# The first stage of a convolution, attention and expert layer: the order of its small inputs, a row subtraction by DMA, and the order of the work

**Trace summary.** One profiled execution on the slowest core, in us unless ns is written; L12 is line 12 of the kernel. 1 busy time (PEld: TensorE's weight loads), 2 busy tenths in 40 slices (PEclk: granted clock), 3 DMA queues, 4 the chain that ended last, 5 costly groups with the idle time before them and its releaser, 6 DMA issues.

```text
span 180.5 us, 2538 instructions; the slowest of 8 cores (176.5 to 180.5 us)
## 1 busy us (share of the span) xinstructions
PE 165.8 (92%) x800; PEld 133.2 (74%) x800; DVE 138.6 (77%) x264; ACT 119.1 (66%) x214; POOL 91.5 (51%) x80
## 2 busy tenths in 40 slices
PE   7999599999987999794999999989999999999981
PEld 7336388899976578673888687858888888888871
DVE  4999946899999998688269384796898587667693
ACT  3655236988455364392588387859788888888850
POOL 8317500498849977993009717642322133332193
PEclk9999756999999999999799999999999999999999
DMA  4999930097000062000481000000000880000001
GB/s 64 289 279 234 204 110 7 0 211 241 4 0 0 0 140 98 0 0 4 112 299 45 0 0 0 2 0 0 4 0 4 171 337 0 4 2 0 0 0 56
DMA packets 3839, 13.17 MB, mean 73 GB/s; under 512 B 509, under 2 KB 1021, under 8 KB 3570
## 3 DMA queue, kind: packets, MB, share of 16 engines
q1 hardware_dynamic: 3538, 11.54, 23.3%
q0 software_dynamic: 288, 1.48, 3.6%
HBM read 12.47 MB, written 0.54 MB: 72 GB/s over the span
## 4 chain that ended last, share of the span: by engine, by line
PE 63%; DVE 20%; issue 6%; DMA 3%; ACT 3%; POOL 3%; SPq 1%; DVEq 0%; POOLq 0%; ACTq 0%
PE ps L760 7%; PE ps L756 7%; PE ps L803 7%; PE ps L757 7%; PE ps L776 7%; PE ps L777 7%; DMA row_sb<-rows 3%; DVE ys L1250 3%; DVE pr L1240 3%; DVE yc L1250 2%; DVE pr L1235 2%; PE ps L546 2%; DVE hid_lo L1426 2%; PE ps L535 2%; PE ps L639 1%
## 5 line engine op out<-in xcount | busy, mean ns | idle before, releaser
L1426 DVE TENSOR_TENSOR hid_lo<-hid,hid_hi 128x496 fp32r<-128x496 f32 x63 | 48.1, 766 | 25.8 <-ACT hid_hi L1029 23.3
L1023 ACT ACTIVATE hid<-ps,start_sb 128x496 f32<-128x496 f32 x64 | 43.3, 676 | 22.7 <-PE ps L760 17.3
L434 POOL TENSOR_TENSOR h<-h,scaled 128x496 f32<-128x496 f32 x15 | 25.5, 1703 | 56.8 <-DVE scaled L1384 56.8
L1029 ACT ACTIVATE hid_hi<-hid 128x496 fp32r<-128x496 f32 x63 | 38.5, 610 | 0.0
L756 PE MATMUL ps<-hl,w_hi 128*128 128x496 f32 x64 | 26.6, 416 | 0.0
L760 PE MATMUL ps<-hl,w_hi 128*128 128x496 f32 x64 | 25.2, 393 | 0.9 <-DVE hl L1291 0.9
L776 PE MATMUL ps<-hid_hi,w_hi 128*128 128x496 f32 (+1 forms) x68 | 25.8, 379 | 0.0
L777 PE MATMUL ps<-hid_hi,w_lo 128*128 128x496 f32 (+1 forms) x68 | 25.7, 378 | 0.0
L757 PE MATMUL ps<-hl,w_lo 128*128 128x496 f32 x64 | 24.9, 390 | 0.0
L803 PE MATMUL ps<-hid_lo,w_hi 128*128 128x496 f32 x60 | 23.7, 396 | 0.8 <-DVE hid_lo L1426 0.8
L625 PE MATMUL ps<-inv_hl,y_hi 124*128 124x248 f32 x48 | 14.3, 298 | 1.8 <-POOL y_lo L391 1.8
(11 more groups left out here) (204 smaller groups left out, 341.2 us busy)
## 6 DMA issues: line engine op xcount, KB each, us to landing
cb<-comb_dram SPq DMA_DIRECT2D x8, 496.0 KB, 8.0
w_raw<-w SPq DMA_DIRECT2D x4, 512.0 KB, 20.1
w_raw<-w SPq DMA_DIRECT2D x2, 1024.0 KB, 8.0
inv_hl<-inv_parts POOLq DMA_DIRECT2D x1, 961.0 KB, 7.4
xt<-x_t SPq DMA_DIRECT2D x2, 375.0 KB, 6.6
out_t<-h SPq DMA_DIRECT2D x2, 248.0 KB, 5.2
lag_table<-lag_dft SPq DMA_DIRECT2D x1, 480.5 KB
fwd_hl<-fwd_parts POOLq DMA_DIRECT2D x1, 480.5 KB, 11.6
```

The lines of the kernel that those rows point to most:

```text
L434: pool.tensor_tensor(h2[t][:], h2[t][:], scaled[e % 2][:], ALU.add).then_inc(added, 1)
L1023: act.activation(hid[j % NH][:], bank[k % 2][:, 0:TOK], ACT.Relu, bias=col(C_B1 + k)).then_inc(hid_r, 1)
L1029: act.activation(hid_hi[j % NR][:], hid[j % NH][:], ACT.Copy).then_inc(hid_h, 1)
L1426: dve.tensor_tensor(hid_lo[k % NR][:], hid[j % NH][:], hid_hi[k % NR][:].bitcast(F32), ALU.subtract).then_inc(hid_l, 1)
```

**Old kernel.**

- median of 3 runs: 182.92 us (182.02 to 188.75)
- profiled execution, its span (slowest core): 180.5 us
- spans of the 8 cores: 176.5 to 180.5 us
- PE busy: 165.8 us (92%)
- DVE busy: 138.6 us (77%)
- ACT busy: 119.1 us (66%)
- POOL busy: 91.5 us (51%)
- granted TensorE clock, 0 to 20 us, 20 to 30 us: 1.00, 0.50
- DMA share, 5 to 20 us: 1.01 to 1.06 in each stretch of 5 us

**Computes.**

```python
# x (32, 375, 128); K = 128, so h has 248 positions of 128 features
tau = sigmoid((x[:, -1] @ W.T + b) / 10 - 3)            # decay of each feature
h = causal_conv(x, tau ** k / sum(tau ** k), K)          # 128 taps, 'VALID'
n = layernorm(h)
a = rpe_net(idx)                                         # idx: the 496 lags
def rpe_net(idx):                                        # small network over the lags
    g = idx @ Wp.T + bp
    for i in range(3):
        g = relu(g / (rms(g) + 1e-8)) @ Wl[i].T + bl[i]
    return relu(g / (rms(g) + 1e-8)) @ Wr.T + br
u, v = silu(n @ Wu.T + bu), silu(n @ Wv.T + bv)          # 384 columns each
h = h + (u * irfft(rfft(v) * rfft(a))) @ Wo.T + bo
n = layernorm(h)
h = h + top2_of_8_experts(n)                             # 128 -> 512 -> 128, relu
```

**Change tried.**

- The bias rows `row_sb` and the first row of the projection (`uv_first_sb`, now 8 x 96 elements and not a copy for each partition) are loaded on ACT's queue; `uv_sb` is loaded ahead of the second tile of x. The load of 384 KB of `uv_first` goes.
- Pool negates the row (768 elements), stores it to DRAM, waits, adds it to all 128 partitions of `uv_sb` with an accumulating DMA that reads the row for each partition, waits, and loads row 0 of `uv` again by a third DMA. `uv_less`, on which `uv_hi` waits, is now the end of that one. The Pool subtraction (L347) goes.
- The roots of the network are kept in PSUM, in the same bank as their input, and `n_rms` goes.
- Orders: on DVE the scale rows stand between the steps of the coefficients and of the scans, and the spreading of the first norm stands behind the sum of squares of the last layer; on ACT `norm_keep(0)` stands behind `t_rms`; on Pool `wr_hi` and `wr_lo` come ahead of the accumulating DMA and around it, and `uv_lo` waits for the first spreading; on PE several waits change places, and nine filling matmuls stand where there were three.

```diff
 def build(nc, x, start, lagw, uv, uv_first, wo, rows, w1, w2, lag_dft, fwd_parts, inv_parts, out):
     comb_dram = nc.dram_tensor("comb_dram", [T, NE * GROUPS, HALF], F32).ap()
+
+    uv_first_dram = nc.dram_tensor("uv_first_dram", [8, UV // 8], F32).ap()
     with ExitStack() as ctx:
         def sem(name):
...
         row_sb = fb("row_sb", [1, R_END])
         lagw_sb = fb("lagw_sb", [P, M_END])
         uv_sb = fb("uv_sb", [P, UV])
-        uv_first_sb = fb("uv_first_sb", [P, UV])
+        uv_first_sb = fb("uv_first_sb", [8, UV // 8])
+        uv_first_neg = fb("uv_first_neg", [8, UV // 8])
+        wr_hi = fb("wr_hi", [P, CH], F32R)[:]
+        wr_lo = fb("wr_lo", [P, CH], F32R)[:]
         iota_i = fb("iota_i", [P, GROUPS, NE], I32)
         coef = fb("coef", [P, 3, B])
         pw = fb("pw", [P, 8, B])
...
         net = ExitStack()
         n_sq = in_sbuf(net)("n_sq", [P, LAGS])
         n_relu = in_sbuf(net)("n_relu", [P, LAGS])
-        n_rms = in_sbuf(net)("n_rms", [1, LAGS])
         net.close()
         g_lo = fb("g_lo", [P, LAGS], F32R)
-        wr_hi, wr_lo = (fb(n, [P, LAGS], F32R)[:, 0:CH] for n in ("wr_hi", "wr_lo"))
+        fb("under_net", [P, LAGS])
         n_scale = [fb(f"n_scale{l}", [1, LAGS]) for l in range(2)]
         t_ss, t_rms, t_scale = (fb(n, [HALF, LQ]) for n in ("t_ss", "t_rms", "t_scale"))
         t_sq = fb("t_sq", [HALF, LQ, P])
...
         start_in, rows_in, lagw_in, wo_in = sem("start_in"), sem("rows_in"), sem("lagw_in"), sem("wo_in")
         uv_in, uv_first_in = sem("uv_in"), sem("uv_first_in")
+        uv_neg, uv_neg_out, uv_added = sem("uv_neg"), sem("uv_neg_out"), sem("uv_added")
         x_in = [sem(f"x_in{t}") for t in range(T)]
         w1_in = [sem(f"w1_in{h}") for h in range(4)]
         lag_dft_in, fwd_hl_in, inv_in = sem("lag_dft_in"), sem("fwd_hl_in"), sem("inv_in")
...
             sp.dma_start(start_sb[:], start).then_inc(start_in, 16)
             sp.dma_start(lagw_sb[:], lagw).then_inc(lagw_in, 16)
             sp.dma_start(xt[0][:], x[:, 0:NB, :]).then_inc(x_in[0], 16)
-            sp.dma_start(row_sb[:], rows).then_inc(rows_in, 16)
+            sp.dma_start(uv_sb[:], uv).then_inc(uv_in, 16)
             for t in range(1, T):
                 sp.dma_start(xt[t][:], x[:, NB * t:NB * t + NB, :]).then_inc(x_in[t], 16)
-            sp.dma_start(uv_sb[:], uv).then_inc(uv_in, 16)
-            sp.dma_start(uv_first_sb[:], uv_first).then_inc(uv_first_in, 16)
             for h in range(4):
                 sp.dma_start(w1_raw[:, 2 * h:2 * h + 2], w1[:, 2 * h:2 * h + 2]).then_inc(w1_in[h], 16)
                 if h == 0:
...
+            pool.wait_ge(uv_first_in, 16)
+            pool.tensor_scalar(uv_first_neg[:], uv_first_sb[:], -1.0, None, ALU.mult).then_inc(uv_neg, 1)
+            pool.wait_ge(uv_neg, 1)
+            pool.dma_start(uv_first_dram, uv_first_neg[:]).then_inc(uv_neg_out, 16)
+            pool.wait_ge(lagw_in, 16)
+            pool.tensor_copy(wr_hi, lagw_sb[:, M_R:M_R + CH]).then_inc(wr_done, 1)
+            pool.wait_ge(uv_neg_out, 16)
             pool.wait_ge(uv_in, 16)
-            pool.wait_ge(uv_first_in, 16)
-            pool.tensor_tensor(uv_sb[:], uv_sb[:], uv_first_sb[:], ALU.subtract).then_inc(uv_less, 1)
+            pool.dma_start(uv_sb[:], bass.AP(uv_first_dram.tensor, uv_first_dram.offset, [[0, P], [1, UV]]),
+                           accum_op=ALU.add).then_inc(uv_added, 16)
+            pool.wait_ge(wr_done, 1)
+            pool.tensor_tensor(wr_lo, lagw_sb[:, M_R:M_R + CH], wr_hi.bitcast(F32), ALU.subtract).then_inc(wr_done, 1)
             pool.wait_ge(start_in, 16)
             pool.tensor_copy(gate_hl[:, 0], start_sb[:, C_WG:C_WG + NE]).then_inc(gate_done, 1)
             pool.wait_ge(gate_done, 1)
             pool.tensor_tensor(gate_hl[:, 1], start_sb[:, C_WG:C_WG + NE], gate_hl[:, 0].bitcast(F32), ALU.subtract
                                ).then_inc(gate_done, 1)
-            pool.wait_ge(net_hw, 5)
-            pool.tensor_copy(wr_hi, lagw_sb[:, M_R:M_R + CH]).then_inc(wr_done, 1)
-            pool.wait_ge(wr_done, 1)
-            pool.tensor_tensor(wr_lo, lagw_sb[:, M_R:M_R + CH], wr_hi.bitcast(F32), ALU.subtract).then_inc(wr_done, 1)
+            pool.wait_ge(uv_added, 16)
+            pool.dma_start(uv_sb[0:1], uv[0:1]).then_inc(uv_less, 16)
             pool.wait_ge(uv_hi_done, 1)
+            pool.wait_ge(spread_done, 1)
             pool.tensor_tensor(uv_lo[:], uv_sb[:], uv_hi[:].bitcast(F32), ALU.subtract).then_inc(uv_lo_done, 1)
             def low_w1(e):
...
                 net_mean(1, h)
                 net_layer(1, h)
             net_bias(1, 0)
+            net_bias(1, 1)
             centred(0)
-            net_bias(1, 1)
             for h in range(2):
                 net_mean(2, h)
             net_last(0)
+            net_last(1)
             variance(0)
-            net_last(1)
             for h in range(2):
                 net_last_bias(h)
+            net_last_scale()
             centred(1)
-            net_last_scale()
+            keep_busy(5, 4, centre)
             spread_rstd(0)
-            keep_busy(3, 4, ident)
             variance(1)
+            keep_busy(4, 4, centre)
             lag_spectrum(0)
             lag_spectrum(1)
             for k in range(GROUPS):
...
         @block.scalar
         def _(act):
+            act.dma_start(row_sb[:], rows).then_inc(rows_in, 16)
+            act.dma_start(uv_first_sb[:], uv_first[1].rearrange("(a n) -> a n", a=8)).then_inc(uv_first_in, 16)
             act.preload_act_table_set("sigmoid_and_others")
             act.wait_ge(z_done, 1)
             act.wait_ge(coef_steps, 1)
...
             def net_rms_row(l, h):
                 act.wait_ge(net_ms, 2 * l + h + 1)
-                act.activation(n_rms[:, half_of(h)], bank[4 * h][0:1, 0:LO], ACT.Sqrt).then_inc(net_rms, 1)
+                act.activation(bank[4 * h][0:1, LO:2 * LO], bank[4 * h][0:1, 0:LO], ACT.Sqrt).then_inc(net_rms, 1)
             def net_in(l, h):
                 act.wait_ge(net_hw, 2 * l + h - 1)
...
             for h in range(2):
                 net_rms_row(2, h)
             norm_rms(0)
-            norm_keep(0)
             act.wait_ge(net_hw, 5)
             act.activation(t_sq[:], bank[1][0:HALF].rearrange("p (q d) -> p q d", q=LQ), ACT.Square
                            ).then_inc(t_sq_done, 1)
-            act.wait_ge(uv_less, 1)
+            act.wait_ge(uv_less, 16)
             act.activation(uv_hi[:], uv_sb[:], ACT.Copy).then_inc(uv_hi_done, 1)
             act.wait_ge(t_steps, 1)
             act.activation(t_rms[:], t_ss[:], ACT.Sqrt, scale=1.0 / P).then_inc(t_rms_done, 1)
+            norm_keep(0)
             norm_in(1)
             norm_keep(1)
             norm_rms(1)
...
                 dve.wait_ge(coef_steps, n - 1)
+            def net_scale_row(l, h):
+
+                dve.wait_ge(net_rms, 2 * l + h + 1)
+                rms = bank[4 * h][0:1, LO:2 * LO]
+                if l == 0:
+                    ins = dve.tensor_scalar(n_scale[0][:, half_of(h)], rms, 1e-8, None, ALU.add)
+                else:
+                    dve.wait_ge(net_scale, 2 * l + h - 1)
+                    ins = dve.scalar_tensor_tensor(n_scale[l % 2][:, half_of(h)], n_scale[(l - 1) % 2][:, half_of(h)],
+                                                   1e-8, rms, ALU.mult, ALU.add)
+                ins.then_inc(net_scale, 1)
+
             dve.wait_ge(tau_done, 1)
             tau = coef[:, 0]
             step(dve.tensor_tensor(pw[:, 1], tau, tau, ALU.mult))
             step(dve.tensor_scalar(den[:, 0], tau, 1.0, None, ALU.add))
             for j in range(1, 7):
+                if j == 4:
+                    net_scale_row(0, 0)
+                if j == 6:
+                    net_scale_row(0, 1)
                 step(dve.tensor_tensor(pw[:, j + 1], pw[:, j], pw[:, j], ALU.mult))
                 step(dve.scalar_tensor_tensor(den[:, j], pw[:, j], 1.0, den[:, j - 1], ALU.add, ALU.mult))
             step(dve.tensor_scalar(coef[:, 1], pw[:, 7], -1.0, None, ALU.mult))
             dve.wait_ge(coef_steps, n)
             step(dve.reciprocal(coef[:, 2], den[:, 6]))
             dve.wait_ge(coef_steps, n)
-
-            def net_scale_row(l, h):
-
-                dve.wait_ge(net_rms, 2 * l + h + 1)
-                if l == 0:
-                    ins = dve.tensor_scalar(n_scale[0][:, half_of(h)], n_rms[:, half_of(h)], 1e-8, None, ALU.add)
-                else:
-                    dve.wait_ge(net_scale, 2 * l + h - 1)
-                    ins = dve.scalar_tensor_tensor(n_scale[l % 2][:, half_of(h)], n_scale[(l - 1) % 2][:, half_of(h)],
-                                                   1e-8, n_rms[:, half_of(h)], ALU.mult, ALU.add)
-                ins.then_inc(net_scale, 1)
             def conv_start(t):
...
                 dve.wait_ge(hi_done, t + 1)
                 dve.tensor_tensor(hl1[t][:, 1], xn1[t], hl1[t][:, 0].bitcast(F32), ALU.subtract).then_inc(lo_done, 1)
```

(19 more changed lines are left out.)

**Effect.** The kernel now needs 6.0% more time.

The changed kernel takes 193.44 us (193.11 to 194.52, 4 runs), against 182.02 and 182.92 us for the kernel before in the same comparison: a ratio of 1.060, with an interval of 1.054 to 1.067. (Runs in which the cores of one die are slowed, or which lie over 1.5% above the fastest of their kernel, are left out of this ratio: two of the kernel before, 188.75 and 188.87 us.) The span of the profiled execution is 192.8 us against 180.5.

The account below looks back on a forecast made before the run. It took a chain of small steps between engines to bound the first stage, with three DMAs and uv_hi delaying t_rms by 4.1 us: 182.9 + 4.1 is 187.0 us. It predicted 186.8 us, 179.0 to 190.0 in 8 cases of 10.

Parts of the forecast that it names:

- the price of the adding DMA: First stage, Pool's queue: the adding DMA moves 384 KB, estimated at 5 us from 961 KB in 7.4 us.
- everything behind t_rms moves with it: Folds, second norm, then lag spectrum (at 26.10 us before) move 4.1 us late with t_rms; all of it reaches the end.
- The store was to be done at about 17.5 us: Small store on Pool's queue, issued at about 5.9 us behind fwd_hl (11.6 us to land), done at about 17.5 us.
- The reload was to take 2.7 us: Third DMA in front of uv_hi, reloading one row: 2.7 us, ending the three DMAs at 25.2 us.
- t_rms was to start at 26.0 us: ACT, behind the DMAs and 0.83 us of uv_hi: t_rms starts at about 26.0 us, not 21.91, 4.1 us late.
- the 187.0 us of the sum: Whole kernel: 182.9 us before plus the 4.1 us delay of t_rms is 187.0 us.
- The savings ahead of it: Chain ahead of t_rms: earlier bias rows, spreading and network rows save at most some 3 us, vanishing in the wait.
- The half us for the bias rows: Start of the first stage: bias rows first on a queue of their own, estimated to save half a us.
- The strongest way to the other side: Store lands by 10 us, DMAs end by 18, ACT never waits, 3 us saved: 179.5 us; faster by over 2%: 0.27.

**Why the prediction was wrong.**

The prediction was slower by 2% (186.8 us, at most 190.0); the kernel takes 193.4 us, slower by 6%. The direction and the mechanism were right, and the size, 4.1 us, was less than half of the loss of 11. The step that failed is the price of the adding DMA, 5 us where it took 9.8; a second, smaller one is that everything behind t_rms moves with it and costs nothing more.

The main cause of the outcome is the series of three DMAs in front of uv_hi. The kernel before with these DMAs and nothing else of the change takes 190.7 us against 182.2, 4.8% of the 6.0%. With the Pool subtraction put back and all new orders kept it is 184.9 us, a ratio whose interval (0.998 to 1.033) includes no change; the lower two of its four runs took 181.9 and 183.6 us. ACT makes uv_hi ahead of t_rms, its root for the last layer of the network and the next step of the critical chain, so late DMAs hold up the whole stage.

Point by point:

- The store was to be done at about 17.5 us. It was, to 17.0 us on the slowest core and to 18 or 19 on others, and for the reason given: on each core it lands 0.3 to 0.6 us behind fwd_hl, which Pool issued ahead of it. But that place is not the only thing that holds it. With fwd_hl issued last, 3 of its 11.5 us went and 8.4 us remained, for 3 KB. The DMA share of the changed kernel is 1.00 to 1.19 in each 5 us from 5 to 20 us; with the w1 loads held back it fell to 0.28 at the end of the store, which took 8.7 us all the same. What else holds it stays open.
- The adding DMA was to take 5 us. This is the term that failed. It took 9.8 us (9.5 in the median). The 5 us were taken from a load of 961 KB in 7.4 us, which ran nearly alone: a load of w2 was issued 0.7 us behind it, but moved only 0.09 of the 1.03 MB that moved from 35 to 41 us. The adding DMA ran beside 1.15 MB of the sync engine's loads, w1 above all. With w1 and wo held back it took 5.8 us, and as a plain copy beside them 7.4 us; by the medians of eight cores, 9.5, 6.1 and 8.1 us, the other loads are worth about 3.4 us and the adding about 1.4. The row of the same queue in the same stretch was the one to scale from: fwd_hl, 480.5 KB in 11.6 us, gives 9.3 us for 384 KB.
- The reload was to take 2.7 us. It took 2.07 us; the forecast had no row behind it.
- t_rms was to start at 26.0 us and not at 21.9. It started at 30.2 us: 8.3 us late and not 4.1. That ACT's order carries the delay was right: with uv_hi moved behind the lag spectrum's copies, and the DMAs as late as ever, t_rms returned to 21.5 us on a core whose network was on time, and the kernel to 188.5 us.
- What hangs on t_rms was to move with it, one for one. It moved by more. From t_rms to the lag spectrum the kernel before needs 4.2 us (21.91 to 26.10), the one with the DMAs alone 3.6 us, the changed kernel 6.35 us: `norm_keep(0)`, put behind t_rms, now gates the spreading product, which PE takes ahead of the second norm, four filling matmuls (1.92 us) and the lag spectrum. The first product with uv_hi stands 2.0 us later than with the DMAs alone (39.2 against 37.3 us, medians of eight cores), about what lies between 4.8% and 6.0% of the time. From t_rms to the first product with uv_hi it is 8.7 us in the changed kernel, and still 8.0 us with its orders and the Pool subtraction, against 7.1 us before and 6.6 with the DMAs alone. So of the 6.4 us between the 187.0 us of the sum and the 193.4 measured, about 4 are the adding DMA less what the store and the reload gave back, and about 2 the new orders behind t_rms. Which of these orders makes it was not tried one by one, nor what the longer stretch at the low clock costs.
- The savings ahead of it, some 3 us, were to vanish in the wait. They did, but no gain was seen without the wait either. With the Pool subtraction put back t_rms started at 20.2 us and not at 21.9 (medians), and of these 1.7 us 0.8 were left at the first product with uv_hi and none in the time. The half us for the bias rows did not come: the first product with them starts at 7.5 us in the median of the cores, as before. With the Pool subtraction put back the spreading took 0.67 us and not 2.24, and the next DVE step of the same chain took 1.79 us and not 0.16, beside the same 1.8 us of Pool's uv_lo. The strongest way to the other side, 179.5 us with all DMAs on time, counted on that saving; with the DMAs away altogether the kernel took 181.9 to 187.0 us.

What moved beside the two transfers, by queue (packets, MB, share of the 16 engines; q0 is Pool's queue, q1 the sync engine's). For the load of 961 KB, 35 to 41 us of the kernel before:

```profile
q0 software_dynamic: 129, 0.94, 71.3%
q1 hardware_dynamic: 11, 0.09, 7.0%
```

For the adding DMA, 17.3 to 27.4 us of the changed kernel:

```profile
q1 hardware_dynamic: 387, 1.15, 45.1%
q0 software_dynamic: 144, 0.39, 20.3%
```

The Trainium skill, in "SBUF — State Buffer" under "Who interferes with whom", says that a DVE instruction with two inputs in SBUF contends with a GpSimd instruction that reads SBUF, that the lock is exclusive, and that the order of issue decides which of the two waits. The traces agree for the small DVE step that combines the roots: 0.16 us with Pool idle, 1.77 to 1.80 us when Pool's uv_lo (1.80 us) starts 0.03 to 0.05 us earlier. On core 0 of the changed kernel they do not tell the order: the spreading is recorded 0.14 us ahead of Pool's wr_lo (1.29 us) and takes 1.98 us. The Trainium skill, in "DMA: Bandwidth & Descriptors" under "Queues, rings and completion order", has each DMA engine take turns between the queues it has work for. The runs agree so far as work of the sync engine's queue lengthens a transfer on Pool's: the adding DMA fell from 9.5 to 6.1 us in the median when the w1 loads were away. Why a store of 3 KB with nothing ahead of it on Pool's queue took 8.1 us stays open.

**What to carry to other kernels.**

A transfer is sized from a row of the trace that ran in the same stretch beside the same load, not from one that ran alone: here a forecast of 5 us became 9.5. Before a compute step is turned into DMAs, count the round trips: a Pool subtraction of 3.1 us that ended 2 us ahead of its reader (slowest core) became three transfers of 11.5, 9.5 and 2 us, and the reader stood ahead of the critical step in its engine's order; late data belong behind everything that does not need them. And an operation moved away from a collision needs a look at what it now runs beside.

**What the runs showed of the hardware.**

A store of 3 KB took 7.0 to 12.7 us from issue to landing behind or beside the loads of the stage, and a 3 KB reload in the quiet stretch behind took 2.07 us. A low DMA share did not make it quick: with w1 held back the share was 0.42 and then 0.28 in the last 4 us of the store, and twelve of the sixteen steps in which it lands had come by 14.2 us, but the last came at 16.3. A mean share over the engines does not say when a transfer lands.

On some cores the matmuls of the network took about twice as long while the profile shows a granted clock of 1.00 in that stretch. In the changed kernel the slowest core, core 3, and core 0 for the same four matmuls:

```profile
8.87 2.02 PE L500 MATMUL ps<-n_scale,row_sb 1*128 1x248 f32 x4
```

```profile
8.29 1.10 PE L500 MATMUL ps<-n_scale,row_sb 1*128 1x248 f32 x4
```

In the kernel before this shows on core 6, in the changed one on cores 3 and 7. In the changed kernel the squares of the last layer start at 23.8 us on core 3 and at 18.4 on core 0; there that lies under the wait for uv_hi. What sets it was not tried, and stays open.
